# Scales of the up units sent from a doubled tile, sixteen source rows at a time, with seven slots

### What does this kernel compute?

```python
x = x + matmul(fake_quant(layernorm(x)), fake_quant(ctx))   # 8 bits, per batch
n = layernorm(x)
W1, W3, W2 = dequant_q40(w1, s1), dequant_q40(w3, s3), dequant_q40(w2, s2)
#   int4 weights, two to a word; one scale for each 64 weights
#   W1, W3: 2752 x 1024; W2: 1024 x 2752
h = silu(n @ W1.T) * (n @ W3.T)
x = x + h @ W2.T
```

### What does the change do?

The lanes of the up units are laid out in steps of 8 instead of 4, so that a row of scales has to be written to 8 neighbouring partitions, from each of two copies. A new tile `s_twice` holds the first 64 rows of `s_late` twice; it is filled by two transfers within SBUF after the scales of unit 4 are sent. Units 5 to 11 then send by one transfer of 16 source rows, each to 8 partitions; unit 4 sends from `s_late` by two transfers. Down units send as before. `s_bc` has seven slots instead of five, so the scales of unit u-1 wait for the slot of unit u-8. The matrices `picks` follow the new layout.

```diff
--- before.py
+++ after.py
@@ -60,9 +60,10 @@
 
 
 LANE = 16
-STEP = 4
+STEP = 8
+DOWN_STEP = 4
 LANES = P // LANE
-QUARTERS = P // (STEP * LANES)
+HALVES = P // (STEP * LANES)
 ROW = NIBS * BANK
 EARLY = 4
 QUARTER = ROW // 4
@@ -87,7 +88,7 @@
 RAW_SLOTS = 4
 NIB_SLOTS = 3
 W_SLOTS = 4
-S_SLOTS = 5
+S_SLOTS = 7
 
 FINE = 4
 
@@ -124,13 +125,14 @@
 
 
 def lane_rows(i):
-    first = STEP * LANES * (i // STEP)
-    return slice(first + i % STEP, first + STEP * LANES, STEP)
+    step = STEP if i < LANES else DOWN_STEP
+    first = step * LANES * (i // step)
+    return slice(first + i % step, first + step * LANES, step)
 
 
 def sent_to(v):
 
-    return sum(16 * (QUARTERS if w < UP_UNITS else 1) for w in SENT_UNITS if w <= v and w % S_SLOTS == v % S_SLOTS)
+    return sum(16 * (HALVES if w == SENT_UNITS[0] else 1) for w in SENT_UNITS if w <= v and w % S_SLOTS == v % S_SLOTS)
 
 
 def weighed_to(u, piece):
@@ -157,6 +159,7 @@
         h_cols = H_PAIRS * 2 * GROUP
         late = sb("late", [P, h_cols + 4 * BANK], F32)
         s_late = sb("s_late", [P, PIECES, ROW], F16)
+        s_twice = sb("s_twice", [P, PIECES, ROW], F16)
         s_early = sb("s_early", [P, PIECES, QUARTER], F16)
         ident16 = sb("ident16", [P, P], F16)
         picks = sb("picks", [P, PICKS, P], F16)
@@ -216,6 +219,7 @@
         raw_in = [sem(f"raw_in{t}") for t in range(RAW_SLOTS)]
         raw_first = sem("raw_first")
         nib_first = sem("nib_first")
+        twice_in = sem("twice_in")
         sent_in = [sem(f"sent_in{t}") for t in range(S_SLOTS)]
         ones_ok = sem("ones_ok")
         picks_ok = sem("picks_ok")
@@ -324,20 +328,34 @@
                     sp.dma_start(raw[:, 0, 0:at], words[:, 0:at]).then_inc(raw_first, 16)
                 sp.dma_start(raw[:, u % RAW_SLOTS, at:flat(u)], words[:, at:flat(u)]).then_inc(raw_in[u % RAW_SLOTS], 16)
 
+            def spread_rows(rows, n):
+
+                rows = rows.rearrange("k i n -> k (i n)").rearrange("k (o n) -> k o n", o=1)
+                return rows.to_broadcast([rows.shape[0], n, PIECES * ROW])
+
+            def send_first(v):
+
+                sp.wait_ge(s_lo_ok[LATE_S], NIBS)
+                for q in range(HALVES):
+                    sp.dma_start(s_bc[P // HALVES * q:P // HALVES * (q + 1), v % S_SLOTS, :, :],
+                                 spread_rows(s_late[lane_rows(v - EARLY), :, :], STEP)).then_inc(sent_in[v % S_SLOTS], 16)
+
+            def put_twice():
+
+                for q in range(HALVES):
+                    sp.dma_start(s_twice[P // HALVES * q:P // HALVES * (q + 1), :, :],
+                                 s_late[0:P // HALVES, :, :]).then_inc(twice_in, 16)
+
             def send_scales(v):
-                if v == SENT_UNITS[0]:
-
-                    sp.wait_ge(s_lo_ok[LATE_S], NIBS)
+                if v >= S_SLOTS:
+                    sp.wait_ge(weighed, weighed_to(v - S_SLOTS, 1))
+                if v < UP_UNITS:
+                    if v == SENT_UNITS[1]:
+                        sp.wait_ge(twice_in, 16 * HALVES)
+                    rows = spread_rows(s_twice[v - EARLY:P:STEP, :, :], STEP)
                 else:
-                    sp.wait_ge(weighed, weighed_to(v - S_SLOTS, 1))
-                rows = s_late[lane_rows(v - EARLY), :, :].rearrange("k i n -> k (i n)").rearrange("k (o n) -> k o n", o=1)
-                if v >= UP_UNITS:
-                    sp.dma_start(s_bc[:, v % S_SLOTS, :, :], rows.to_broadcast([LANES, LANE, PIECES * ROW])).then_inc(
-                        sent_in[v % S_SLOTS], 16)
-                    return
-                for q in range(QUARTERS):
-                    sp.dma_start(s_bc[P // QUARTERS * q:P // QUARTERS * (q + 1), v % S_SLOTS, :, :],
-                                 rows.to_broadcast([LANES, STEP, PIECES * ROW])).then_inc(sent_in[v % S_SLOTS], 16)
+                    rows = spread_rows(s_late[lane_rows(v - EARLY), :, :], LANE)
+                sp.dma_start(s_bc[:, v % S_SLOTS, :, :], rows).then_inc(sent_in[v % S_SLOTS], 16)
 
             sp.dma_start(x2[:, :], x).then_inc(x_in, 16)
             sp.dma_start(late[:, 0:TABLE_COLS], tables).then_inc(tables_in, 16)
@@ -347,8 +365,8 @@
             for u in range(NU):
                 load(u)
                 if u == RAW_SLOTS - 1:
-
-                    send_scales(SENT_UNITS[0])
+                    send_first(SENT_UNITS[0])
+                    put_twice()
                 if u == RAW_SLOTS:
                     sp.dma_start(ident16[:, :], ident16_in).then_inc(ident16_in_s, 16)
                 if u - 1 in SENT_UNITS[1:]:
@@ -386,8 +404,8 @@
             for i in range(PICKS):
 
                 src = ident[:, lane_rows(i)].rearrange("p (q k c) -> p q k c", q=1, c=1)
-                nc.gpsimd.tensor_copy(picks[:, i, :].rearrange("p (q k c) -> p q k c", q=QUARTERS, k=LANES),
-                                      src.to_broadcast([P, QUARTERS, LANES, STEP])).then_inc(picks_ok, 1)
+                nc.gpsimd.tensor_copy(picks[:, i, :].rearrange("p (q k c) -> p q k c", q=HALVES, k=LANES),
+                                      src.to_broadcast([P, HALVES, LANES, STEP])).then_inc(picks_ok, 1)
 
             pool.wait_ge(sc_ok, 1)
             nc.gpsimd.tensor_scalar(k(SA), k(G), 1.0 / W_SCALE, None, ALU.mult).then_inc(outer_ok, 1)
```

### What did one profiled run look like?

One profiled execution on the slowest core, in us unless ns is written; L12 is line 12 of the kernel. 1 busy time (PEld: TensorE's weight loads), 2 busy tenths in 40 slices (PEclk: granted clock), 3 DMA queues, 4 the chain that ended last, 5 costly groups with the idle time before them and its releaser, 6 DMA issues.

```text
span 137.8 us, 1949 instructions; the slowest of 8 cores (133.1 to 137.8 us)
## 1 busy us (share of the span) xinstructions
PE 127.1 (92%) x725; PEld 65.8 (48%) x725; DVE 103.8 (75%) x123; ACT 70.3 (51%) x79; POOL 13.3 (10%) x41
## 2 busy tenths in 40 slices
PE   2296999798999999999999999999999999999990
PEld 2295766473545944433334454434344544534440
DVE  0279987999999969495877969598895999946012
ACT  4099988779879705070517325543655462521200
POOL 1173200048900000000000000000000000000000
PEclk9999999999988888888888888888888899889998
DMA  2999999999999999994978789856475755530022
GB/s 74 259 303 310 287 337 294 377 265 257 294 268 344 251 356 245 338 251 202 328 232 309 279 256 307 191 181 180 193 197 177 189 170 174 192 136 2 5 78 76
DMA packets 7561, 31.56 MB, mean 229 GB/s; under 512 B 1024, under 2 KB 1280, under 8 KB 5888
## 3 DMA queue, kind: packets, MB, share of 16 engines
q1 hardware_dynamic: 7552, 31.44, 73.2%
HBM read 22.52 MB, written 0.52 MB: 167 GB/s over the span
## 4 chain that ended last, share of the span: by engine, by line
PE 81%; DVE 8%; DMA 4%; ACT 3%; issue 1%; POOL 0%; DVEq 0%; ACTq 0%
PE ps L921 70%; DMA x<-in_x 4%; PE ps L947 3%; PE ps L834 3%; PE ps L820 2%; PE ps L877 1%; DVE hT L602 1%; DVE smax L617 1%; DVE s_late L630 1%; DVE xT L790 1%; ACT wdq L427 1%; DVE wdq L699 1%; ACT s_bc L465 1%; ACT ps L497 1%; DVE wdq L590 0%
## 5 line engine op out<-in xcount | busy, mean ns | idle before, releaser
L699 DVE TENSOR_TENSOR wdq<-nibs,s_bc 128x4096 f16<-128x4096 int16 (+3 forms) x48 | 74.8, 1596 | 16.1 <-DMA s_bc<-s_late 14.9
L921 PE MATMUL ps<-wdq,xT 128*128 128x512 f16 (+1 forms) x288 | 68.0, 401 | 0.7 <-DVE wdq L699 0.4
L445 ACT ACTIVATE nibs<-raw 128x2048 int32<-128x2048 int32 (+3 forms) x20 | 30.9, 1552 | 39.5 <-DMA raw<-in_packed 37.5
L921 PEld LDWEIGHTS ps<-wdq,xT 128*128 128x128 f16 x288 | 29.5, 105 | 36.0 <-issue 31.4
L921 PE MATMUL ps<-wdq,hT 128*128 128x512 f16 x132 | 32.4, 403 | 0.0
L921 PEld LDWEIGHTS ps<-wdq,hT 128*128 128x128 f16 x132 | 12.9, 100 | 17.0 <-issue 6.9
L834 PE MATMUL ps<-ones 128*128 128x128 f16 x137 | 11.1, 250 | 4.0 <-DMA x<-in_x 4.0
L487 ACT COPY hT<-ps 128x1024 f16<-128x1024 f16 (+2 forms) x12 | 8.5, 742 | 10.1 <-PE ps L947 10.1
L834 PEld LDWEIGHTS ps<-ones 128*128 128x128 f16 x137 | 10.3, 115 | 5.0 <-DMA x<-in_x 4.2
L427 ACT ACTIVATE wdq<-wdq,x,cst 128x1024 int32<-128x1024 f32 (+1 forms) x9 | 9.4, 1089 | 0.5 <-DMA wdq<-in_ctx 0.5
L820 PE MATMUL ps<-hT,late 128*128 128x512 f16 x32 | 8.4, 378 | 0.8 <-DVE hT L602 0.7
(11 more groups left out here) (89 smaller groups left out, 59.9 us busy)
## 6 DMA issues: line engine op xcount, KB each, us to landing
raw<-in_packed SPq DMA_DIRECT2D x13, 1024.0 KB, 20.3
s_bc<-s_late SPq DMA_DIRECT2D x32, 128.0 KB
s_bc<-s_late SPq DMA_DIRECT2D x8, 512.0 KB
wdq<-in_ctx SPq DMA_DIRECT2D x7, 512.0 KB, 11.7
raw<-in_packed SPq DMA_DIRECT2D x4, 512.0 KB, 18.2
raw<-in_packed SPq DMA_DIRECT2D x2, 384.0 KB, 20.6
late<-in_tables SPq DMA_DIRECT2D x1, 710.0 KB, 7.3
x<-in_x SPq DMA_DIRECT2D x1, 514.0 KB, 5.2
```

What stands on the lines that cost most here:

```text
L445: nc.scalar.activation(nibs[:, u % NIB_SLOTS, at:flat(u)], raw[:, u % RAW_SLOTS, at:flat(u)], ACT.Copy, scale=float(2 ** LOW_SHIFT)).then_ ...
L699: nc.vector.tensor_tensor(dst, src, by.to_broadcast([P, k1 - k0, NIBS * n]), ALU.mult).then_inc(weighed, 1)
L921: ins = nc.tensor.matmul(ps[:, acc_bank(u), 0:n], turned[:, row, tile + kk, :], w, start=begin, stop=end)
```

### What were the times without the change?

| what | value |
|---|---|
| time, median of 3 runs | 139.07 us (138.14 to 141.37) |
| profiled execution: its own time / span | 139.58 us / 137.8 us |
| median span and granted clock, cores 0 to 3 | 135.3 us, 0.977 |
| median span and granted clock, cores 4 to 7 | 137.2 us, 0.895 |
| span of core 2 / core 7 | 137.3 us / 137.8 us |
| core 7: TensorE / VectorE / ScalarE busy | 127.1 / 103.8 / 70.3 us |
| core 7 / core 2: VectorE idle until a transfer into `s_bc` came | 14.9 us / 20.0 us |
| core 2: ScalarE idle until a transfer into `raw` came | 39.6 us |
| transfers of core 7 | 31.56 MB, 229 GB/s on average |

### What was predicted before the run?

Two limits were assumed: TensorE idling while VectorE waits for scales on core 2, and busy TensorE at a lowered clock on core 7. From 139.07 us, -2.5 - 0.5 + 1.8 = -1.2 gave 137.9 us, range 135.4 to 140.4.

### Faster or slower?

Change in run time: +3.4%.

| what | before | after |
|---|---|---|
| time, median of 4 executions each | 139.5 us (138.14 to 141.37) | 144.08 us (142.79 to 144.95) |
| ratio to before | | 1.0345, 95% interval 1.0188 to 1.0502 |
| profiled execution: its own time / slowest span | 139.58 / 137.8 us | 142.79 / 141.0 us |
| median span and clock, cores 0 to 3 | 135.3 us, 0.977 | 136.2 us, 0.998 |
| median span and clock, cores 4 to 7 | 137.2 us, 0.895 | 138.2 us, 0.993 |

The changed kernel is slower and outside the range of the prediction; that it is slower by over 2% is likely, but the interval starts at 1.9%.

What follows compares the result with a forecast made beforehand.

Steps and rivals of the forecast that it cites:

- What the copy delays: DMA queue: the copy delays everything behind it by 1.8 us, including unit 5's scales that core 2's chain runs through.
- The copy's price: DMA queue: two transfers of 0.26 MB, at 290 GB/s and a share of 0.97, add 1.8 us.
- The gain from the reads: Core 2 before 87 us: fewer issues and sixteen source rows shrink scale waits of units 5 to 11, saving 2.5 us.
- the two further slots: Core 2, 87 to 114 us: two more slots save some 0.5 us of TensorE's 4.8 us idle.
- SyncE's wait for the copy: SyncE: waiting for the copy, it issues the next units' weights later, costing another 1 us.
- My way to a slower kernel: Sixteen-row reads save no time, copy's 1.8 us stays, SyncE loses 1 us: 142.0 us; slower by over 2% given 0.13.
- The lower clock: TensorE: when denser it may lose its gain to the lower clock, as on core 7, giving no change; within 2% given 0.63.
- The prediction's second limit: Core 7, 59 to 114 us: TensorE always busy at clock 0.81 and 0.84, so earlier scales buy nothing.

### Why was the prediction wrong?

**The main cause.** The change made the kernel slower (144.08 us against 139.5, ratio 1.0345) because of the copy that fills the doubled tile. Taking out that copy and the wait for it brought the changed kernel to 137.89 us against 138.01 for the old one; adding nothing but the copy to the old kernel made it 142.94 against 138.01. About half of that price is its 0.52 MB, and the other half comes of its form, as each of its two transfers writes one half of the 128 rows: between 30 and 39 us the old kernel's queue moved 271 to 284 GB/s on the eight cores, with the copy by halves 214 to 251. The same 0.52 MB in one transfer of 128 rows, or in two of every second row, ran at 283 to 316 GB/s there and gave 140.34 and 140.28 us. Averaged over cores and executions the span grew by 1.9 to 2.0 us with those two and by 3.8 us with the copy by halves. Sent by halves but read from HBM it still gave 142.52 us, so it is the written half and not the reading within SBUF. The Trainium skill has this rule in "SBUF — State Buffer", section "Door 1: The DMA port swizzle": a transfer to rows 0 to 63 reaches half of SBUF's ports (196 GB/s measured for 1 MiB against 328 for 128 rows), and its section "Can I just issue two DMAs to hit both halves?" says that two such transfers do not run side by side. Our traces agree with the first (214 to 251 GB/s by halves against 283 to 316 over all rows), as far as rates of a shared queue can show it; no row here shows the second by itself.

**What the copy delays: right in kind, by another path.** I said that the copy delays everything behind it in the DMA queue, and named the scales of unit 5 as what the waiting core runs through. The loss came through the queue, but through the weights of unit 4: ScalarE could start on them at 43.4 us (median of the cores) instead of 39.9, and the chain of the slowest core is from there on one load of weights behind another, each four units apart.

**The copy's price: the step that failed.** I charged 0.52 MB at the 290 GB/s of the queue, 1.8 us, as if the queue kept its rate whatever it carries. For the bytes alone this was nearly right: sent over the whole tile they cost 140.34 - 138.25 = 2.1 us, or 140.28 - 137.51 = 2.8 us with every second row (the interval of the latter allows 1.6 to 3.9%), and 1.9 to 2.0 us of span on the average core. In the form that the change has the copy cost 142.94 - 138.01 = 4.9 us, over twice the estimate. With it and almost no gain from the rest (below) the sum comes out at +4.8 us, and 144.08 - 139.5 = 4.6 us was measured.

**The gain from the reads: mis-sized too.** I expected 2.5 us from fewer issues and sixteen source rows, and 0.5 us from the two further slots. With everything of the change but the copy and its wait (units 5 to 11 took sixteen other rows of the same size), the kernel was 0.1 us below the old one by the medians, and at best 1.1% by the interval, so 3.0 us was at least twice too much. The issues did shrink, from 2.9 us a unit to 0.54 to 0.97 us for most, and so did the idle time of TensorE between 59 and 87 us, to 0 to 1.7 us a core where cores 0 to 3 of the old kernel idled 1.7 to 3.2. On the average core that was worth 1.3 us (132.0 against 133.3 us of span), under half of the 3.0 us. I had taken this idle time whole as a gain of the slowest core; why that core kept nothing of it stays open. The queue still set the pace, with little more moved in that window: 260 to 279 GB/s, where the old kernel's cores moved 238 to 273. What the two further slots are worth was not tried by itself.

**SyncE's wait for the copy: not the danger I took it for.** My way to a slower kernel had the copy's 1.8 us whole, reads that win nothing and 1 us lost because SyncE stands before it can issue the next weights: 142.0 us (its terms give 141.9). SyncE did stand 2.4 to 6.8 us on the eight cores. With the copy kept and that wait removed the kernel took 144.77 us against 138.01, ratio 1.0513 (1.0401 to 1.0624), no less than with the wait (1.0345), so the wait adds little or nothing beside the traffic. The outcome came on the side of this rival, but by the copy's shape, which it had not priced.

**The lower clock: did not come.** I had thought that a denser TensorE might fall to the lower clock and lose its gain. TensorE became less dense, and the profile shows 0.998 and 0.993 on the two dies, against 0.977 and 0.895 before. That is no gain of the change: in 29 later executions of the old kernel no core's mean clock was under 0.96. The prediction's second limit, a core that is busy all the time at 0.81, belongs to the one execution that was profiled.

**Left open.** With eight-row reads by two transfers in the new layout, and no copy, the kernel took 146.58 us and moved 211 to 232 GB/s between 59 and 87 us. The sixteen-row reads are therefore good in that layout. Whether the source rows 8 apart or the writing by halves makes that form slow was not tried; the old kernel's transfers write only 32 rows of one half each and moved 238 to 273 GB/s there, which speaks for the source rows but does not show it. Why the changed kernel's window of 30 to 39 us is slower still (169 to 228 GB/s) than the old kernel's with the copy (214 to 251) is open too. Its unit 4 is sent by two transfers of eight rows, but without the copy that form left this window at 261 to 283 GB/s, so it would have to be the two together.

### What carries over to other kernels?

Price a transfer by the rows that it writes and not only by its bytes: here two transfers to the two halves of the rows cost about twice what the same bytes cost over all rows (3.8 to 4.2 us of span on the average core against 1.9 to 2.0), and in a full queue everything behind them pays. An added transfer ahead of a chain of loads that hands its delay on through its slots moves the end of the kernel; shape it so that it spans all rows, or try it at a place where the queue is less full (which no run here did). Before counting on a gain from earlier small transfers, look whether the engine behind waits for the large ones too, and whether the slowest core is the one that gains.

### What did the runs show of the hardware beyond that?

A gap in TensorE's work cost the clock as well. On core 7 of the changed kernel TensorE did nothing from 45 to 50 us, waiting for unit 4's weights, and came back at a granted clock of 0.50 (of its two levels, 1.2 GHz); between 55 and 60 us it still showed 0.91, and 1.00 after that. Windows of core 7:

```profile
45.00:50.00 5.00, 0.00 (x0) 0.00 (x0) 0.49 (x1) 2.49 (x2) 0.00 (x0) 0.91 0.86 275
50.00:55.00 5.00, 4.95 (x27) 3.90 (x28) 4.66 (x3) 2.33 (x2) 0.00 (x0) 0.50 1.00 255
55.00:60.00 5.00, 5.00 (x21) 2.01 (x20) 2.90 (x3) 2.31 (x3) 0.00 (x0) 0.91 1.02 249
```

The DMA share is no measure of what the queue can still carry: between 59 and 87 us it was 0.80 to 0.91 in the old kernel and 1.02 to 1.03 with sixteen-row reads and no copy, at 238 to 273 and 260 to 279 GB/s, and with the eight-row reads by two transfers it was 0.80 to 0.85 at only 211 to 232 GB/s. The Trainium skill's "DMA: Bandwidth & Descriptors", section "Why a DMA increments its semaphore by 16 and not by 1", says that a transfer whose outermost dimension is 8 runs on at most eight of the sixteen engines. The old transfers of eight source rows would then leave half of the engines without scales; the rise of the share agrees, though no row here tells the engines apart.
